# The bias product of a fused attention and expert layer moved behind batch 1's query transposes, and GpSimd's first rounding made to wait for the query remainders

## The chip, the cores and the metric

The kernel runs on the eight cores of one Trainium2 chip. Each core takes two of the sixteen batches (called 0 and 1 below) and has its own copy of all weights; the cores do not talk to each other. The metric is the time of one execution on the device in microseconds (us), that of the slowest core.

## What is computed

For each batch of 128 tokens with 256 features, cross attention over 128 context tokens, then a feed-forward layer with 128 experts that share 8 basis functions, of which the best four are weighed, and a shared expert:

```python
x = x + xattn(layernorm(x), ctx, ctx, Wc, bc)
x = x + ffn(layernorm(x), ...)

def xattn(q, k, v, Wc, bc):      # 16 heads of 16, keys and values in 4 groups
    scores = einsum('bghsd,bgtd->bghst', qh, kh) * scale
    out = einsum('bghst,bgtd->bghsd', softmax(scores), vh)
    return out @ Wc.T + bc

def ffn(x, ...):
    topk_p, topk_idx = top_k(softmax(xt @ w_router), 4)
    basis = silu(xt @ w_gate) * (xt @ w_up)           # T x 8 x 128
    mix = p / (sum(p) + EPS)                          # p: squared amplitudes of an expert
    out = sum of the chosen experts, each (mix * basis) @ w_down, weighed
    return out + (silu(xt @ shared_w_gate) * (xt @ shared_w_up)) @ shared_w_down
```

## The kernel before

There is no loop over tiles: all data fits, and every engine has its list of calls, written out by hand, one per helper. The order of these lists is the order of execution on the engine; semaphores tie the engines together. An argument n is the batch, h a half of the heads, v = 2h + p one of four units of a batch, c one of the two halves of the 256 features.

**Front (attention).** All large products are made from operands rounded to the fast 32-bit format, with a remainder beside each: `q_hi` (VectorE, L991) rounds the normalised queries, `q_lo` (VectorE, L998) takes the remainder, and `q_again` puts a second copy. `transpose_q(n, h)` (TensorE, L667) waits for both remainders of its half and for the copy. ScalarE or VectorE copies its result out of PSUM, `max_scores(n, v)` (L680) makes the scores whose maxima VectorE takes (`maxima`, L1029), `transpose_q_max(n, h)` (L694) brings these maxima beside the queries, and `scores(n, v)` (L709) makes the scores less their maximum, of which ScalarE takes the exponential (`exps`, L487). `values(n, h)` (L728) multiplies by the values, `transpose_values` (L736) turns the result, `reciprocal` and `divide` (L1034, L1039) normalise, `transpose_attn` (L742) and `project(n, p)` (L753) follow.

Two small chains feed it. `broadcast_bias` (L637) spreads the bias over the partitions by a product with one row of ones, into bank 7; `mean_of_bias` (ScalarE, L506) and `add_bias` (VectorE, L1004, one per batch) read it. `transpose_projection` (L646) turns `Wc` by four transposes, into the same bank 7, and so waits for both; `sum_projection` (L1010) and `evacuate_wcT` (L440) read it. `project` wants the second, `add_projection` (L1061) both.

**Back (experts).** `transpose_y(n)` (L761), `y_hi(n)` (ScalarE, L500) and `y_lo(n)` (VectorE, L1065) give the operands of `route(n)` (L771) and of all wide products (`gate`, `up`, `shared_in`, L789, each half a triple of matmuls with 512 columns). These want the weights split likewise: the rounded part `weight_hi(i)` comes from GpSimd for pieces 0 and 2 (L346) and from ScalarE for pieces 4, 1 and 3 (L519), the remainder `weight_lo(i, c)` always from GpSimd (L352). The rest is the choice of four experts on VectorE and ScalarE, the products with it, and the way down.

All loads are issued by SyncE in one list: x[0], context, x[1], bias, `Wc`, then the weights. TensorE begins with 18 products of ones (`keep_warm`, L632).

Of the kernel before, what the change touches and what calls it, by code (L numbers as in the profile page):

```python
# [29 lines left out]
P = 128  # L30
# [14 lines left out]
def build(nc, x, ctx_in, wc, bc, w_router, w_gate, w_up, w_down, amplitudes, expert_scale,  # L45
# [20 lines left out]
    with ExitStack() as stack:  # L66
# [109 lines left out]
        ps_w = bank[7]  # L176
        ps_pv = [bank[1], bank[7]]
# [138 lines left out]
        def _(pool):  # L316
# [80 lines left out]
            copy_values(0)  # L397
# [13 lines left out]
            weight_lo(2, 1)  # L411
            weight_lo(4, 0)
            weight_lo(4, 1)
            weight_lo(1, 0)
            rsqrt2(0)
            weight_lo(3, 0)
            split_down_lo()
            weight_lo(1, 1)
            rsqrt2(1)
            weight_lo(3, 1)  # L420
            split_shared_lo(0)
            sum_to_four(0)
            sum_to_two(0)
            sum_to_one(0)
            sum_first_half(1)
# [4 lines left out]
        def _(act):  # L430
# [72 lines left out]
            def mean_of_bias():  # L503

                act.wait_ge(bias_ps, 1)
                nc.scalar.activation(bias_share[:, :], ps_w[:, 0:D], ACT.Copy, scale=1.0 / D,  # L506
                                     accum_out=bias_mean[:, 0:1]).then_inc(bias_mean_done, 1)
# [64 lines left out]
            evacuate_kT(0)  # L572
            evacuate_qT(0, 1)
            evacuate_kT(1)
            normalize_second()
            mean_of_bias()
# [3 lines left out]
            exps(0, 0)  # L580
            exps(0, 1)
            evacuate_q_max(0, 1)
            evacuate_wcT()
            evacuate_values(0, 0)
            exps(0, 2)
            exps(0, 3)
            split_router_hi()
            evacuate_q_max(1, 0)
            evacuate_values(0, 1)
            evacuate_q_max(1, 1)  # L590
            evacuate_attnT(0, 0)
            exps(1, 0)
            evacuate_attnT(0, 1)
            exps(1, 1)
            exps(1, 2)
# [3 lines left out]
            square_amplitudes()  # L599
            weight_hi(4)  # L600
            evacuate_values(1, 1)
            weight_hi(1)
            evacuate_attnT(1, 0)
            evacuate_attnT(1, 1)
            split_down_hi()
            copy_logits(0)
            weight_hi(3)
            tanh_shared(0)
            y_hi(1)
            tanh(0, 1)  # L610
            copy_logits(1)
            exp_logits(0)
            tanh(0, 0)
            copy_chosenT(0)
            evacuate_sT(0)
            tanh_shared(1)
            split_shared_hi(0)
            exp_logits(1)
            evacuate_sT(1)
            tanh(1, 0)  # L620
            copy_chosenT(1)
            split_shared_hi(1)
            tanh(1, 1)
# [4 lines left out]
        def _(pe):  # L628
# [5 lines left out]
            def broadcast_bias():  # L634

                pe.wait_ge(bias_loaded, 16)
                nc.tensor.matmul(ps_w[:, 0:D], nc.const_aps.tensor(1.0, [1, P], F32), bias_row[:, :], start=True, stop=True  # L637
                                 ).then_inc(bias_ps, 1)
# [105 lines left out]
            def project(n, p):  # L744
# [3 lines left out]
                if p == 0:  # L748
                    if n == 0:
                        pe.wait_ge(qT_done[1][1], 2)  # L750
                    else:
                        pe.wait_ge(q_max_done[1], 4)
# [125 lines left out]
            keep_warm(18, bank[3])  # L878
# [7 lines left out]
            broadcast_bias()  # L886
            max_scores(0, 2)
            transpose_q_max(0, 0)
            transpose_q(1, 0)
            max_scores(0, 3)  # L890
            transpose_q(1, 1)
            scores(0, 0)
            transpose_projection()
            scores(0, 1)
            transpose_q_max(0, 1)
            max_scores(1, 0)
            max_scores(1, 1)
            values(0, 0)
            scores(0, 2)
            max_scores(1, 2)  # L900
            scores(0, 3)
            max_scores(1, 3)
            transpose_q_max(1, 0)
            transpose_values(0, 0)
            values(0, 1)
            transpose_attn(0, 0)
            transpose_q_max(1, 1)
            transpose_values(0, 1)
            scores(1, 0)
# [11 lines left out]
            gate(0, 1, 0)  # L921
# [4 lines left out]
            project(1, 0)  # L926
            shared_in(0, 0)
            project(1, 1)
            shared_in(0, 1)
            gate(0, 1, 1)  # L930
            transpose_y(1)
            gate(0, 0, 1)
            up(0, 0, 0)
            route(1)
            up(0, 1, 0)
            shared_in(1, 0)
            transpose_chosen(0)
            transpose_shared(0)
            shared_in(1, 1)
            mix_experts(0)  # L940
            up(0, 0, 1)
            up(0, 1, 1)
            gate(1, 0, 0)
            transpose_shared(1)
            gate(1, 0, 1)
            up(1, 0, 0)
            transpose_chosen(1)
            gate(1, 1, 0)
            mix_experts(1)
# [4 lines left out]
            transpose_mixed()  # L954
            up_quarter(1, 1, 0)
# [12 lines left out]
        def _(dve):  # L968
# [31 lines left out]
            def add_bias(n):  # L1000
# [3 lines left out]
                nc.vector.scalar_tensor_tensor(out=xcb[n][:, :], in0=ps_w[:, 0:D], scalar=bias_mean[:, 0:1], in1=xc[n][:, :],  # L1004
# [203 lines left out]
            q_lo(0, 0)  # L1208
            q_lo(0, 1)
            stats_of(1)  # L1210
            evacuate_qT_first(0)
            moments_of(1)
            evacuate_qT_first(1)
            variance(1)
            center(1)
# [6 lines left out]
            add_bias(0)  # L1222
            add_bias(1)
# [6 lines left out]
            mean_of_inputs(0)  # L1230
            maxima(1, 2)
            maxima(1, 3)
            reciprocal(0, 0)
            divide(0, 0)
            reciprocal(0, 1)
            divide(0, 1)
            add_projection(0)
# [87 lines left out]
```

## Time and profile before

| | us |
|---|---|
| median of 3 runs | 52.6 (52.48 to 53.31) |
| the profiled execution | 52.61 |
| its slowest core, first to last instruction | 50.8 |
| fastest core | 47.2 |
| busy on the slowest core: TensorE / VectorE / ScalarE / GpSimd | 45.0 / 33.7 / 28.1 / 28.4 |

The profile is one execution; its page shows the slowest core, here core 1. In a row of the timeline the first number is the start in us from the start of the span, the second how long the row lasts; then come the engine (PE is TensorE, PEld its loads of stationary operands, DVE is VectorE, ACT ScalarE, POOL GpSimd), the line of the program, the operation, what is written and read, and the number of instructions merged into the row. The end of a matmul is modelled, and following matmuls overlap, so the distance from start to start says what a group costs.

### The profile page before, as it was taken

The numbers are of one execution on the slowest core, as the hardware profiler recorded it, in microseconds if no ns is written. First come the engines' busy times: TensorE is split into PE (matmuls) and PEld (weight loads), VectorE is DVE, ScalarE is ACT, GpSimd is POOL, SyncE is SP. The second block draws the span as 40 slices with busy tenths as digits, with TensorE's granted clock in tenths as the row PEclk, the third lists the DMA queues.
The fourth block names the chain that finished last, engine by engine and source line by source line (L and its number), as shares of the span: only waits on it lengthen the run. The fifth ranks groups of instructions, "written<-read, shape, count | busy, mean of one in ns | idle before, by whom it ended". The sixth has DMA issues, their size and how long they took to land.

```text
span 50.8 us, 960 instructions; the slowest of 8 cores (47.2 to 50.8 us)
## 1 busy us (share of the span) xinstructions
PE 45.0 (89%) x267; PEld 35.0 (69%) x267; DVE 33.7 (66%) x122; ACT 28.1 (55%) x66; POOL 28.4 (56%) x38
## 2 busy tenths in 40 slices
PE   3997499999899998899899999997999999999700
PEld 3662488759699593774296887883887788999400
DVE  2972768889987797304354089799889987880520
ACT  4803760774395999696995775564672641502000
POOL 3103604369999975900059999998640088880000
PEclk9999999999999999999999999999999999999999
DMA  0425899999988300000000000000000000000032
GB/s 0 131 68 179 100 163 190 339 393 408 364 243 260 111 6 13 0 0 0 6 0 0 0 0 0 0 0 0 0 0 0 0 13 0 0 0 0 0 120 86
DMA packets 3734, 4.06 MB, mean 80 GB/s; under 512 B 785, under 2 KB 2706, under 8 KB 3730
## 3 DMA queue, kind: packets, MB, share of 16 engines
q1 hardware_dynamic: 3730, 4.01, 26.9%
q8 instruction: 2, 0.03, 0.3%
q14 instruction: 2, 0.02, 0.1%
HBM read 3.75 MB, written 0.26 MB: 79 GB/s over the span
## 4 chain that ended last, share of the span: by engine, by line
PE 63%; DVE 12%; ACT 6%; DMA 6%; issue 4%; POOL 2%; SPq 1%; ACTq 0%; POOLq 0%
PE bank L789 23%; PE bank L680 7%; DMA ctx_sb<-in_ctx 6%; PE bank L667 5%; ACT probs L487 4%; PE bank L709 3%; PE bank L870 3%; DVE q_parts L1029 3%; PE bank L694 2%; PE bank L728 2%; PE bank L637 2%; PE bank L858 2%; PE bank L753 2%; PE bank L875 2%; PE bank L771 2%
## 5 line engine op out<-in xcount | busy, mean ns | idle before, releaser
L352 POOL TENSOR_TENSOR w_lo<-w_all,w_hi 128x512 fp32r<-128x512 f32 x10 | 12.7, 1286 | 4.4 <-ACT w_hi L519 4.4
L789 PE MATMUL bank<-w_hi,yT_hi 128*128 128x512 f32 (+1 forms) x22 | 9.4, 428 | 0.0
L789 PE MATMUL bank<-w_hi,yT_lo 128*128 128x512 f32 (+1 forms) x22 | 8.2, 374 | 0.0
L789 PE MATMUL bank<-w_lo,yT_hi 128*128 128x512 f32 (+1 forms) x22 | 8.2, 374 | 0.0
L1029 DVE TENSOR_REDUCE q_parts<-bank 128x4 fp32r<-128x512 f32 x8 | 5.2, 686 | 0.9 <-PE bank L680 0.7
L487 ACT ACTIVATE probs<-bank 128x512 f32<-128x512 f32 x8 | 4.7, 599 | 1.2 <-PE bank L709 1.1
L680 PE MATMUL bank<-kT,qT 128*128 128x256 f32 x16 | 4.8, 407 | 0.1
L1147 DVE SCALAR_TENSOR_TENSOR bases<-bank,coeff,gated 128x128 f32<-128x128 f32 x16 | 4.5, 343 | 0.4 <-PE bank L789 0.4
L789 PEld LDWEIGHTS bank<-w_hi,yT_lo 128*128 128x128 f32 x22 | 4.1, 188 | 0.8
L632 PE MATMUL bank<-const-bfloat16-1.0 128*128 128x256 bf16 x18 | 4.0, 414 | 0.8 <-PEq L1312 0.8
L789 PEld LDWEIGHTS bank<-w_hi,yT_hi 128*128 128x128 f32 x22 | 4.2, 189 | 0.7 <-DVE bases L1147 0.2
L789 PEld LDWEIGHTS bank<-w_lo,yT_hi 128*128 128x128 f32 x22 | 4.2, 190 | 0.4
L709 PE MATMUL bank<-q_maxT,kT 128*128 128x256 f32 x16 | 4.1, 354 | 0.0
L680 PEld LDWEIGHTS bank<-kT,qT 128*128 128x128 f32 x16 | 3.4, 272 | 0.9 <-issue 0.9
L547 ACT ACTIVATE tanh_g<-bank,rstd 128x512 f32<-128x512 f32 x4 | 2.7, 686 | 2.1 <-PE bank L789 2.1
L346 POOL TENSOR_TENSOR w_hi<-w_all,const-float32-1.0 128x1024 fp32r<-128x1024 f32 x2 | 3.8, 1938 | 0.0
L632 PEld LDWEIGHTS bank<-const-bfloat16-1.0 128*128 128x128 bf16 x18 | 2.5, 142 | 1.8 <-issue 0.7
L476 ACT ACTIVATE qT<-bank 128x512 fp32r<-128x512 f32 x3 | 1.8, 598 | 2.9 <-PE bank L667 2.9
L709 PEld LDWEIGHTS bank<-q_maxT,kT 128*128 128x128 f32 x16 | 2.8, 222 | 0.8 <-issue 0.6
L519 ACT ACTIVATE w_hi<-w_all 128x1024 fp32r<-128x1024 f32 x3 | 3.2, 1069 | 0.0
L481 ACT ACTIVATE q_maxT<-bank 128x512 fp32r<-128x512 f32 x4 | 2.4, 596 | 1.2 <-PE bank L694 1.2
L998 DVE TENSOR_TENSOR q_parts<-normed,q_parts 128x128 fp32r<-128x128 f32 x4 | 2.9, 739 | 0.2 <-ACT normed L467 0.2
(133 smaller groups left out, 102.3 us busy)
## 6 DMA issues: line engine op xcount, KB each, us to landing
w_all<-in_L_ffn_w_gate SPq DMA_DIRECT2D x2, 512.0 KB, 7.6
w_all<-in_L_ffn_w_up SPq DMA_DIRECT2D x2, 512.0 KB, 8.9
rows<-in_x SPq DMA_DIRECT2D x2, 128.0 KB, 3.1
wc_sb<-in_L_xattn_Wc SPq DMA_DIRECT2D x1, 256.0 KB, 4.6
w_all<-in_L_ffn_shared_w_gate SPq DMA_DIRECT2D x1, 256.0 KB, 7.7
w_all<-in_L_ffn_shared_w_up SPq DMA_DIRECT2D x1, 256.0 KB, 8.7
down_sb<-in_L_ffn_shared_w_down SPq DMA_DIRECT2D x1, 256.0 KB, 7.4
out<-out_sb SPq DMA_DIRECT2D x2, 128.0 KB, 1.8
```

Of the source, the lines that this page charges most:

```text
L346: nc.gpsimd.tensor_tensor(piece(w_hi, i), piece(w_all, i), nc.const_aps.tensor(1.0, [P, KC, W], F32), ALU.mult).then_inc(w_hi_done[i], 1)
L352: nc.gpsimd.tensor_tensor(piece(w_lo, i)[:, c, :], piece(w_all, i)[:, c, :], f32(piece(w_hi, i)[:, c, :]), ALU.subtract).then_inc(w_lo_don ...
L487: nc.scalar.activation(probs[n][v][:, :, :].rearrange("t x s -> t (x s)"), ps_score[v % 2][:, :], ACT.Exp, scale=SCORE_SCALE).then_inc(pro ...
L519: nc.scalar.activation(piece(w_hi, i), piece(w_all, i), ACT.Copy).then_inc(w_hi_done[i], 1)
L547: nc.scalar.activation(tanh_g[half][n][:, :], ffn_bank(n, "gate", half)[:, :], ACT.Tanh, scale=rstd2[n][:, 1:2]).then_inc(tanh_done[half][ ...
L632: nc.tensor.matmul(dst[:, 0:W // 2], ones[:, 0:P], ones[:, 0:W // 2], start=True, stop=True)
L680: t = nc.tensor.matmul(ps_max[p][:, 2 * T * j:2 * T * (j + 1)], qT[n][:, h, 2 * p + j, :], kT[:, n, h, :, :].rearrange("r a t -> r (a t)") ...
L709: t = nc.tensor.matmul(ps_score[p][:, 2 * S * a:2 * S * (a + 1)], kT[:, n, h, a, :], q_maxT[n][:, h, 2 * p:2 * p + 2, :].rearrange("r j s ...
L789: t = nc.tensor.matmul(ffn_bank(n, what, half)[:, 0:width], l[n][:, c, :], r[:, c, col:col + width], start=(c == 0 and i == 0), stop=(c == ...
L998: nc.vector.tensor_tensor(q_place(n, h, 1), half_of(normed[n], h), f32(q_place(n, h, 0)), ALU.subtract).then_inc(q_lo_done[n], 2)
L1029: nc.vector.tensor_reduce(places[:, p, :, :, 3 * DH], ps_max[p][:, :].rearrange("s (j a t) -> s j a t", a=2, t=T), AX.X, ALU.max).then_inc ...
L1147: nc.vector.scalar_tensor_tensor(out=bases[n][:, k, :], in0=src, scalar=coeff[n][:, k:k + 1], in1=gated[half][n][:, i * I:(i + 1) * I], op ...
```

## The change

The diff does four things. (1) `broadcast_bias` gets bank 2 of its own (`ps_bias`), waits for batch 1's second query transposes to have been copied out of that bank, and stands after `max_scores(1, 0)`; `transpose_projection` stands where it was and waits no longer for the readers of the bias, only for the identity. (2) GpSimd's `weight_hi` waits for all remainders of batch 1's queries. (3) `mean_of_bias` and `add_bias` move back accordingly. (4) The lists of all engines but SyncE are in another order in many places. No instruction is added or taken away, and SyncE's list of loads is as it was.

```diff
+        ps_bias = bank[2]
@@ GpSimd
             def weight_hi(i):
                 pool.wait_ge(w_loaded[i], 16)
+                pool.wait_ge(q_lo_done[1], 4)
...
-            copy_values(0)
+            copy_values(1)
...
             weight_hi(0)
-            weight_hi(2)
-            copy_values(1)
-            weight_lo(2, 0)
+            copy_values(0)
             weight_lo(0, 0)
             weight_lo(0, 1)
+            weight_hi(2)
+            weight_lo(2, 0)
@@ TensorE
             def broadcast_bias():
                 pe.wait_ge(bias_loaded, 16)
-                nc.tensor.matmul(ps_w[:, 0:D], ...
+                pe.wait_ge(qT_done[1][1], 2)
+                nc.tensor.matmul(ps_bias[:, 0:D], ...
             def transpose_projection():
                 pe.wait_ge(wc_loaded, 16)
-                pe.wait_ge(bias_mean_done, 1)
-                pe.wait_ge(xcb_done, 2)
+                pe.wait_ge(ident_made, 1)
...
-            keep_warm(18, bank[3])
+            keep_warm(18, bank[5])
@@ VectorE
             q_lo(1, 1)
-            add_bias(0)
-            add_bias(1)
             maxima(0, 2)
...
+            maxima(1, 3)
+            add_bias(1)
+            add_bias(0)
             reciprocal(0, 1)
...
+            mix_powers()
             keep_four(0)
...
+            choose(0)
             moments2_of(1)
             shared_basis(0)
```

TensorE's list from the place of the bias product to the first products of batch 1's maxima (L637 is the bias product, L646 the projection's transposes, L667 and L694 transposes of queries, L680 and L709 the two kinds of scores). Before:

```order
L637 MATMUL bank<-bias_row,const-float32-1.0 128x256
L680 MATMUL bank<-kT,qT 128x256 x2
L694 MATMUL bank<-ident_r,q_parts 128x128 x4
L667 MATMUL bank<-ident_r,q_parts 128x128 x4
L680 MATMUL bank<-kT,qT 128x256 x2
L667 MATMUL bank<-ident_r,q_parts 128x128 x4
L709 MATMUL bank<-q_maxT,kT 128x256 x2
L646 MATMUL bank<-ident_f,wc_sb 128x128 x4
L709 MATMUL bank<-q_maxT,kT 128x256 x2
L694 MATMUL bank<-ident_r,q_parts 128x128 x4
L680 MATMUL bank<-kT,qT 128x256 x4
L728 MATMUL bank<-probs,v_ones 32x256 x4
```

And now, where each line number is two or three higher:

```order
L648 MATMUL bank<-ident_f,wc_sb 128x128 x4
L682 MATMUL bank<-kT,qT 128x256 x2
L696 MATMUL bank<-ident_r,q_parts 128x128 x4
L682 MATMUL bank<-kT,qT 128x256 x2
L669 MATMUL bank<-ident_r,q_parts 128x128 x8
L711 MATMUL bank<-q_maxT,kT 128x256 x4
L696 MATMUL bank<-ident_r,q_parts 128x128 x4
L682 MATMUL bank<-kT,qT 128x256 x2
L640 MATMUL bank<-bias_row,const-float32-1.0 128x256
L682 MATMUL bank<-kT,qT 128x256 x2
L711 MATMUL bank<-q_maxT,kT 128x256 x4
L730 MATMUL bank<-probs,v_ones 32x256 x4
```

The bias product has moved behind both query transposes and the first two `scores`; the projection's transposes stand in its place; the third and fourth `scores` of batch 0 now stand ahead of `values(0, 0)` (L730).

GpSimd's list from the copies of the queries to the remainder of the router (`w_hi` is the rounding of the weights, `w_lo` their remainder, `v_ones` the copy of the values). Before:

```order
L341 TENSOR_TENSOR q_parts<-q_parts,const-float32-1.0 128x2x4x16 x2
L346 TENSOR_TENSOR w_hi<-w_all,const-float32-1.0 128x2x512 x2
L336 COPY v_ones<-ctx_sb 128x4x16
L352 TENSOR_TENSOR w_lo<-w_all,w_hi 128x512 x3
L358 TENSOR_TENSOR router_lo<-router_sb,router_hi 128x256
```

And now:

```order
L342 TENSOR_TENSOR q_parts<-q_parts,const-float32-1.0 128x2x4x16 x2
L348 TENSOR_TENSOR w_hi<-w_all,const-float32-1.0 128x2x512
L337 COPY v_ones<-ctx_sb 128x4x16
L354 TENSOR_TENSOR w_lo<-w_all,w_hi 128x512 x2
L348 TENSOR_TENSOR w_hi<-w_all,const-float32-1.0 128x2x512
L354 TENSOR_TENSOR w_lo<-w_all,w_hi 128x512
```

The second rounding has moved behind the remainders of the first piece, and the copy that follows the first rounding is now batch 0's.

ScalarE's list up to the rounding of batch 1's `y` (`yT_hi`). Before, the piece ahead of it:

```order
L519 ACTIVATE w_hi<-w_all 128x2x512
L492 ACTIVATE valuesT<-bank 128x256
L519 ACTIVATE w_hi<-w_all 128x2x512
L496 ACTIVATE attnT<-bank 128x128 x2
L523 ACTIVATE down_hi<-down_sb 128x512
L532 ACTIVATE logits<-bank 128x128
L519 ACTIVATE w_hi<-w_all 128x2x512
L553 ACTIVATE tanh_s<-bank,rstd 128x256
L500 ACTIVATE yT_hi<-bank 128x256
```

And now, from batch 0's rounding to batch 1's:

```order
L502 ACTIVATE yT_hi<-bank 128x256
L494 ACTIVATE valuesT<-bank 128x256
L521 ACTIVATE w_hi<-w_all 128x2x512
L498 ACTIVATE attnT<-bank 128x128
L534 ACTIVATE logits<-bank 128x128
L498 ACTIVATE attnT<-bank 128x128
L521 ACTIVATE w_hi<-w_all 128x2x512 x2
L538 ACTIVATE bank,exp_sum<-logits,neg_top,rstd 128x128
L525 ACTIVATE down_hi<-down_sb 128x512
L549 ACTIVATE tanh_g<-bank,rstd 128x512
L555 ACTIVATE tanh_s<-bank,rstd 128x256
L502 ACTIVATE yT_hi<-bank 128x256
```

The exponential of batch 0's logits (L538) and one `tanh_g` (L549) now stand ahead of batch 1's `yT_hi`; both stood behind it.

## Rows read from the trace of the kernel before

**Rows 1.** Spans and mean granted TensorE clock of two cores.
```profile
core 1: 50.8 us, clock 0.999
core 3: 47.2 us, clock 1.000
```

**Rows 2.** Timeline of core 1, TensorE: start, duration, engine, line.
```profile
9.57 1.22 PE L637 MATMUL bank<-bias_row,const-float32-1.0 1*128 1x256 f32 x2
10.72 0.80 PE L680 MATMUL bank<-kT,qT 128*128 128x256 f32 x2
11.31 0.67 PE L694 MATMUL bank<-ident_r,q_parts 128*128 128x128 f32 x4
...
12.28 0.76 PE L680 MATMUL bank<-kT,qT 128*128 128x256 f32 x2
13.19 0.72 PE L667 MATMUL bank<-ident_r,q_parts 128*128 128x128 f32 x4
13.71 0.76 PE L709 MATMUL bank<-q_maxT,kT 128*128 128x256 f32 x2
14.26 1.05 PE L646 MATMUL bank<-ident_f,wc_sb 128*128 128x128 f32 x4
14.97 0.78 PE L709 MATMUL bank<-q_maxT,kT 128*128 128x256 f32 x2
...
16.91 0.64 PE L728 MATMUL bank<-probs,v_ones 128*32 128x256 f32 x8
...
25.48 0.30 PE L771 MATMUL bank<-router_hi,yT_hi 128*128 128x128 f32 x1
```

**Rows 3.** Timeline of core 1, VectorE and GpSimd.
```profile
10.79 2.29 DVE L998 TENSOR_TENSOR q_parts<-normed,q_parts 128x128 fp32r<-128x128 f32 x2 [0.23 <-ACT normed L467]
...
11.00 3.84 POOL L346 TENSOR_TENSOR w_hi<-w_all,const-float32-1.0 128x1024 fp32r<-128x1024 f32 x2
```

**Rows 4.** Timeline of core 3.
```profile
8.93 0.50 PE L680 MATMUL bank<-kT,qT 128*128 128x256 f32 x2
...
9.78 0.54 DVE L998 TENSOR_TENSOR q_parts<-normed,q_parts 128x128 fp32r<-128x128 f32 x2 [0.28 <-ACT normed L467]
...
10.82 3.75 POOL L346 TENSOR_TENSOR w_hi<-w_all,const-float32-1.0 128x1024 fp32r<-128x1024 f32 x2 [0.84 <-DMA w_all<-in_L_ffn_w_gate]
...
11.16 0.47 PE L709 MATMUL bank<-q_maxT,kT 128*128 128x256 f32 x2
...
13.37 0.64 PE L728 MATMUL bank<-probs,v_ones 128*32 128x256 f32 x8
...
21.93 0.30 PE L771 MATMUL bank<-router_hi,yT_hi 128*128 128x128 f32 x1
```

**Rows 5.** Core 2, busy time by stretch; the number before the last two is the clock.
```profile
10.00:12.00 2.00, 2.00 (x13) 1.99 (x12) 1.91 (x2) 1.10 (x4) 2.00 (x2) 0.50 0.94 298
...
14.00:16.00 2.00, 2.00 (x21) 1.66 (x20) 1.69 (x5) 1.49 (x4) 2.00 (x4) 0.87 0.94 294
```

**Rows 6.** Timeline of core 2, TensorE.
```profile
10.01 0.80 PE L680 MATMUL bank<-kT,qT 128*128 128x256 f32 x2
```

**Rows 7.** Core 5, busy time by stretch.
```profile
12.00:14.00 2.00, 2.00 (x23) 1.45 (x21) 1.52 (x5) 1.82 (x5) 2.00 (x2) 1.00 1.03 337
```

**Rows 8.** Timeline of core 1, ScalarE.
```profile
24.85 1.07 ACT L519 ACTIVATE w_hi<-w_all 128x1024 fp32r<-128x1024 f32 x1
25.80 0.40 ACT L492 ACTIVATE valuesT<-bank 128x256 f32<-128x256 f32 x1
...
31.50 0.39 ACT L500 ACTIVATE yT_hi<-bank 128x256 fp32r<-128x256 f32 x1 [0.45 <-PE bank L761]
```

**Rows 9.** Core 1, waits of TensorE's matmuls from 24 us to the end.
```profile
PE bank L778 <- DVE chosen L1110: 0.4, 1, 0.4
```

**Rows 10.** DMA issues: KB each, us from issue to landing.
```profile
wc_sb<-in_L_xattn_Wc SPq DMA_DIRECT2D x1, 256.0 KB, 4.6
```

**Rows 11.** The page's costliest groups: busy us, mean ns, idle before and its releaser.
```profile
L352 POOL TENSOR_TENSOR w_lo<-w_all,w_hi 128x512 fp32r<-128x512 f32 x10 | 12.7, 1286 | 4.4 <-ACT w_hi L519 4.4
```

More of the change, by code:

```diff
@@ L636, in broadcast_bias @@
                 pe.wait_ge(bias_loaded, 16)
-                nc.tensor.matmul(ps_w[:, 0:D], nc.const_aps.tensor(1.0, [1, P], F32), bias_row[:, :], start=True, stop=True
+                pe.wait_ge(qT_done[1][1], 2)
+                nc.tensor.matmul(ps_bias[:, 0:D], nc.const_aps.tensor(1.0, [1, P], F32), bias_row[:, :], start=True, stop=True
                                  ).then_inc(bias_ps, 1)
@@ L885, in _ @@
             max_scores(0, 1)
-            broadcast_bias()
+            transpose_projection()
             max_scores(0, 2)
             transpose_q_max(0, 0)
+            max_scores(0, 3)
             transpose_q(1, 0)
-            max_scores(0, 3)
             transpose_q(1, 1)
             scores(0, 0)
-            transpose_projection()
             scores(0, 1)
@@ L896, in _ @@
             max_scores(1, 0)
+            broadcast_bias()
             max_scores(1, 1)
+            scores(0, 2)
+            scores(0, 3)
             values(0, 0)
-            scores(0, 2)
             max_scores(1, 2)
-            scores(0, 3)
-            max_scores(1, 3)
             transpose_q_max(1, 0)
             transpose_values(0, 0)
+            max_scores(1, 3)
             values(0, 1)
             transpose_attn(0, 0)
+            scores(1, 0)
+            transpose_values(0, 1)
             transpose_q_max(1, 1)
-            transpose_values(0, 1)
-            scores(1, 0)
             scores(1, 1)
@@ L1262, in _ @@
             invert_powers()
+            reciprocal(1, 1)
+            divide(1, 1)
+            mean_of_inputs(1)
+            best_logits(0)
+            mix_powers()
+            keep_four(0)
+            negate_top(0)
+            mean_of_residual(1)
+            add_projection(1)
+            mark_four(0)
+            stats2_of(1)
+            gate_shared(0)
+            half_reciprocal(0)
+            y_lo(1)
+            choose(0)
+            moments2_of(1)
             shared_basis(0)
-            mix_powers()
-            variance2(1)
-            gate(0, 1)
-            choose(0)
             best_logits(1)
             gate(0, 0)
+            variance2(1)
+            guard_sum(0)
+            keep_four(1)
+            gate(0, 1)
+            half_reciprocal(1)
             negate_top(1)
-            guard_sum(0)
-            half_reciprocal(1)
             invert_sum(0)
+            mark_four(1)
             weigh(0)
+            choose(1)
+            for k in range(0 * HALF_K, (0 + 1) * HALF_K):
+                basis(0, k)
+            for k in range(1 * HALF_K, (1 + 1) * HALF_K):
+                basis(0, k)
+            guard_sum(1)
             gate_shared(1)
             shared_basis(1)
-            keep_four(1)
-            mark_four(1)
-            for k in range(0 * HALF_K, (0 + 1) * HALF_K):
-                basis(0, k)
-            choose(1)
-            for k in range(1 * HALF_K, (1 + 1) * HALF_K):
-                basis(0, k)
             gate(1, 0)
-            guard_sum(1)
             invert_sum(1)
```

121 lines of the change are left out of this document (53 added, 68 removed).

## Prediction

> **What bounds the kernel now.** I read the list of cores first, because the time is that of the slowest of eight. The profiled execution took 52.61 us; its slowest core, core 1, spans 50.8 us, so about 1.8 us lie around the span. It stands 0.01 us above the median of the three runs (52.6), so the sums below need no correction. The cores are far apart: 50.8 on core 1, 47.2 on core 3 [rows 1], with one program and equal work. So the next view is the timeline of core 1 beside that of core 3.
>
> The back half is the same on both. From `route(0)` (L771, 25.48 on core 1, 21.93 on core 3) to the end of the span it is 25.3 us on either core, and from `values(0,0)` (L728, 16.91 and 13.37) to `route(0)` it is 8.57 and 8.56 us [rows 2, 4]. In the back half TensorE is the bound: the view of waits shows one wait of a matmul, 0.4 us [rows 9]. So all 3.5 us between the cores arise before L728, and a saving before L728 or between L728 and L771 goes to the end one for one.
>
> Two things differ there. First, VectorE's remainders `q_lo(1, h)` (L998) take 2.29 us on core 1, with GpSimd's `weight_hi(0)` (L346) starting at 11.00 inside them, and 0.54 us on core 3, where L346 starts only at 10.82, after them [rows 3, 4]. So a large GpSimd instruction holds up this kind of VectorE instruction by 1.75 us. Second, the clock of TensorE. Core 2's rows show 0.50 granted, the lower level of 1.2 GHz, in 10 to 12 us, and its pair of L680 at 10.01 takes 0.80 us [rows 5, 6]; core 1's pair at 10.72 takes 0.80 us as well, core 3's at 8.93 only 0.50 [rows 2, 4]. So core 1 ran at 1.2 GHz there, although its mean clock on the page is 0.999. At that level TensorE itself is the bound of the front: on core 1 each group of [rows 2] starts as the one ahead ends, and of the 1.75 us of late remainders only 0.15 us appear as a gap (the L680 at 12.28 and its 0.76 us end at 13.04, `transpose_q(1,1)`, L667, starts at 13.19).
>
> **The change, part by part, on core 1.**
>
> *Order at the low clock.* Where `broadcast_bias` (L637) stood, at 9.57, `transpose_projection` now stands; between it and the first `scores` come L680, L694, L680 and two L667. From start to start, the rows of core 1 give L646 0.71 (14.26 to 14.97), L680 0.59 (10.72 to 11.31), L694 and a L667 together 0.97 (11.31 to 12.28), the other L667 0.52 (13.19 to 13.71) [rows 2]: 9.57 + 0.71 + 0.59 + 0.97 + 0.59 + 0.52 = 12.95 for the first `scores`, against 13.71. The projection's matrix lands 4.6 us after its issue [rows 10]; it is the fifth load of SyncE's list, and even issued at 4 us it would be in time. The 1.15 us of L637 (9.57 to 10.72) move to after `max_scores(1,0)`.
>
> *The wait on GpSimd.* `weight_hi(0)` now waits for `q_lo(1,1)`. I take core 3's 0.54 us for the two remainders: they end at 10.79 + 0.54 = 11.33. The second L667 wants them at 12.43; without the wait they would end at 13.08 and cost 0.6 us there, so in the new order the wait is worth 0.6 us, and in the old one it was worth 0.15. Its price: GpSimd starts L346 at 11.33, not 11.00. Behind it stand `copy_values(0)`, now after that rounding (11.33 + 1.92, half of 3.84, gives 13.25), which `values(0,0)` needs about 16, and the remainders L352. GpSimd later sits idle 4.4 us before an L352, for `w_hi` of ScalarE [rows 11], so 0.3 us vanish there. Cost nothing; with that cover gone, 0.3.
>
> *The clock.* Whether it rises earlier, no row can say. On core 2 it rose in 14 to 16 us (0.87), on core 5 it is 1.00 in 12 to 14 [rows 5, 7]; on core 1 it rose after the L709 at 14.97, whose pair still took 0.78 [rows 2]. What ran ahead of each rise was L667, L709 and L646 in close succession; L637 was not among it. The new order puts L646 and five other groups in one piece, 9.57 to 12.95, without L637 and without the gap at 13.04. Bounds: it rises at about 13.0, or at 16.5 as before. I take 13.0, because what has then run is nearest to what stood ahead of the rises.
>
> *From the first scores to `values(0,0)`.* At the high clock core 3 takes 2.21 us (11.16 to 13.37) for two L709, L646, L694, two L680 and their waits [rows 4]. New in it are L637, half of 1.15 us, 0.6, and two more L709 pairs (0.3 each: half of core 1's 0.55); L646 (half of 0.71) goes: 2.21 + 0.6 + 0.6 - 0.35 = 3.06, so `values(0,0)` starts at 16.0, 0.9 earlier.
>
> *From `values(0,0)` to `route(0)`.* The two L709 pairs no longer stand in these 8.57 us, so the second batch of exponentials starts 0.6 us earlier relative to it. New on VectorE are two `add_bias` (0.86 us), now between the last maxima and `reciprocal(0,1)`; this engine had been waiting for TensorE before that reciprocal, so they hide. I take 8.57 - 0.6 = 7.97; the bounds are 8.57, where the relay of exponentials, maxima and divisions sets the pace whatever TensorE has done, and 7.7, with one more pair's 0.3 off. `route(0)`: 24.0 against 25.48, a gain of 1.5.
>
> *The back half.* Same instructions, other order. The 0.4 us wait [rows 9] goes, since `choose(0)` now stands ahead of the shared basis. The new risk is ScalarE: eleven instructions stand between `y_hi(0)` and `y_hi(1)`, three of them roundings of weights at 0.95 us from start to start (24.85 to 25.80) [rows 8]; the other eight I put at 0.33 each, a little under the 0.40 that an L492 takes alone. 3 x 0.95 + 8 x 0.33 = 5.5 us, plus 0.6 in which `attnT(1,1)` is waited for, counted from about 0.4 ahead of `route(0)`: `y_hi(1)` starts 5.7 after `route(0)`. Before, it started 6.0 after (31.50 against 25.48), and no matmul waited for it [rows 9]; the same seven triples of L789 stand between the two `route` calls in both orders. So it fits with 0.3 us of slack. I count 0 for the back half, between -0.4 and +0.6.
>
> Sum for core 1: 50.8 - 1.5 = 49.3, with 1.8 around it 51.1. Cores that had the high clock and the late remainders gain up to 1.75 us and aren't the slowest.
>
> The Trainium skill's page "SBUF — State Buffer", section "SBUF: two separate sides", has VectorE and GpSimd take one shared pair of ports for a whole instruction, whoever starts first. By that rule the second L998 lasts to the end of the GpSimd instruction at 12.94, and the trace agrees (13.08). The sum would be the same by it, but it names a further place: `mix_powers` on VectorE now stands ahead of `add_projection(1)` and could stand behind a L352 (1.29 us at most), which the slack of `transpose_y(1)` takes.
>
> **The rivals.**
>
> *Clock as before (rises at about 16.5).* For it: core 2 has TensorE busy for 2.00 of the 2 us from 10 to 12, at 0.50, and rose only in 14 to 16 [rows 5]. Against it: L637 ran there until 10.01. Then after 12.95 come, at the low clock, two L709 (1.1), L694 (0.5), L680 (0.59), L637 (1.15): 16.3; then three pairs (0.9): `values(0,0)` at 17.2, `route(0)` at 25.15. A gain of 0.3: 52.3.
>
> *Slower: the clock rises later than before.* The place is the swap: a matmul leaves the front, transposes come in. Against it: L646 stood in what ran ahead of the rises. Each us at 1.2 GHz that was at 2.4 costs up to half a us; staying low to the `values(0,1)` (about 19.2) costs 1.35 on top of the 52.3 of the rival above: 53.7. It decides from a rise after 19.2. The skill's page "TensorE: Matmul & The Clock Gate", section "Part 4: PE-mode transpose", says that transposes do not count as a busy TensorE as matmuls do; by that rule this rival holds.
>
> *A new wait in the back half.* ScalarE's queue to `y_hi(1)` runs over by 0.5 to 1 us: beyond 0.3 us of slack each us goes to the end. 51.1 + 0.2 to 0.7: 51.3 to 51.8.
>
> *More than the sum.* The clock rises 0.4 us earlier still (0.2 gained), the stretch L728 to L771 is 7.7 (0.3) and the back half gives its 0.4: 50.2.
>
> **How the numbers follow.** A measurement of this kernel tells about 2% from no change: faster is under 51.55, slower over 53.65. Forecast 0.50 (50.5 to 51.5); clock as before 0.24 (52.0 to 52.7); new wait 0.12, half of it still under 51.55; slower 0.08 (53.7); more than the sum 0.06 (50.2). Faster: 0.50 + 0.06 + 0.06 = 0.62, less 0.02 for a sum that is off, 0.60; slower 0.08; within 2% 0.32. The range is 50.1 to 52.7; it leaves out the slower case and the edges.
>
> **What would show it.** Right: L998 at 0.3 us each on every core, the first `scores` of core 1's kind at 13.0, the pairs after it at 0.3 to start with, L728 at 16, L771 at 24.0 and 25.3 us from there to the end. Wrong: pairs of 0.55 until 16.5 (second rival) or 19 (slower); a matmul L771 of batch 1 that waits for ScalarE's `yT_hi`; or a distance L728 to L771 over 8.6, which would say that `mean_of_bias` and `add_bias` have come onto the chain.

## The result, and the profile after

The changed kernel takes 50.29 us (median of 6 runs, 49.57 to 52.70) against 52.70 (52.48 to 53.31); the ratio is 0.9445, 95% interval 0.933 to 0.956. The ratio is taken without the executions in which several cores lost time at a lower granted clock, while the medians take them in. The forecast was 51.1, so the direction was right, and the gain was larger than the 1.5 of the sum: 2.4 us by the medians, and 2.9 by the ratio, which puts the changed kernel at 49.7 beside the 52.6 of the prediction, below its range of 50.1 to 52.7. The profiled execution took 49.98 us, with a slowest core of 47.8.

The list of cores of the changed kernel (span, mean granted TensorE clock), the view of [rows 1]:

```profile
core 1: 47.6 us, clock 0.964
...
core 3: 45.6 us, clock 1.000
core 4: 47.8 us, clock 0.964
core 5: 45.5 us, clock 1.000
```

The cores still differ, but by 2.3 us instead of 3.6. TensorE's timeline on core 4, which answers to [rows 2] (L648 is the projection's transposes, L640 the bias product, L682, L711, L730, L773 stand for L680, L709, L728, L771 of before):

```profile
6.28 0.50 PE L657 MATMUL bank<-ident_r,k_parts 128*128 128x128 f32 x4 [1.59 <-POOL k_parts L331]
...
8.13 0.76 PE L682 MATMUL bank<-kT,qT 128*128 128x256 f32 x2 [0.27 <-DVE qT L1023]
...
9.71 1.05 PE L648 MATMUL bank<-ident_f,wc_sb 128*128 128x128 f32 x4
10.41 0.78 PE L682 MATMUL bank<-kT,qT 128*128 128x256 f32 x2
10.99 0.58 PE L696 MATMUL bank<-ident_r,q_parts 128*128 128x128 f32 x4
11.41 0.47 PE L682 MATMUL bank<-kT,qT 128*128 128x256 f32 x2
11.71 0.79 PE L669 MATMUL bank<-ident_r,q_parts 128*128 128x128 f32 x8
12.34 0.72 PE L711 MATMUL bank<-q_maxT,kT 128*128 128x256 f32 x4
...
15.37 0.64 PE L730 MATMUL bank<-probs,v_ones 128*32 128x256 f32 x8
...
23.21 0.30 PE L773 MATMUL bank<-router_hi,yT_hi 128*128 128x128 f32 x1
```

L682 takes 0.76 at 8.13, 0.78 at 10.41 and 0.47 at 11.41: the clock was low from about 7.9 and rose at about 11.3, behind the transposes of the projection. The busy time by stretch of this core shows it (the number before the last two is the clock), beside [rows 5]:

```profile
8.00:10.00 2.00, 1.87 (x10) 1.91 (x11) 1.57 (x6) 1.04 (x3) 0.67 (x2) 0.50 0.95 266
10.00:12.00 2.00, 2.00 (x16) 2.00 (x15) 2.00 (x6) 0.78 (x3) 1.09 (x3) 0.67 1.04 330
12.00:14.00 2.00, 2.00 (x19) 1.75 (x17) 1.77 (x6) 2.00 (x5) 2.00 (x3) 1.00 1.04 347
```

VectorE's second remainders and GpSimd's first rounding on core 4, in answer to [rows 3], and the page's row for GpSimd's remainders, in answer to [rows 11]:

```profile
10.75 0.71 DVE L1000 TENSOR_TENSOR q_parts<-normed,q_parts 128x128 fp32r<-128x128 f32 x2
11.61 1.90 POOL L348 TENSOR_TENSOR w_hi<-w_all,const-float32-1.0 128x1024 fp32r<-128x1024 f32 x1 [0.29 <-DVE q_parts L1000]
L354 POOL TENSOR_TENSOR w_lo<-w_all,w_hi 128x512 fp32r<-128x512 f32 x10 | 12.6, 1284 | 0.3 <-ACT w_hi L521 0.3
```

The pair takes 0.71 us instead of 2.29, and 0.27 to 0.51 each on all eight cores. GpSimd's idle 4.4 us ahead of the remainders is 0.3 now, and nothing waits for it. The first transposes of k (L655 before, L657 now) start when a core's data is there, which differs by core and by run. So I count the stages from there:

| stage | before, core 1 | after, core 4 | before, core 3 | after, core 3 |
|---|---|---|---|---|
| first transpose of k at | 5.79 | 6.28 | 5.46 | 4.77 |
| to the first `scores` | 7.92 | 6.06 | 5.70 | 5.21 |
| to `values(0,0)` | 3.20 | 3.03 | 2.21 | 3.16 |
| to `route(0)` | 8.57 | 7.84 | 8.56 | 7.84 |
| to TensorE's last product (L875, L877) | 21.51 | 20.80 | 21.45 | 20.81 |
| to the end of the span | 3.8 | 3.8 | 3.8 | 3.8 |

Core 3 had the high clock in both. From k to `route(0)` it needs 16.21 us instead of 16.47: at 2.4 GHz the new front order is worth only 0.3 us. Core 4 needs 16.93 where core 1 needed 19.69. These two late cores arrived differently (core 1 was low from its first transpose of k, core 4 fell behind it), but over the five longest cores now it is 16.7 to 17.0, and over the six longest before 18.7 to 19.9. So most of the front's gain is clock. And every core gains 0.7 between `route(0)` and the last product. (On cores 0 and 1 the stretch behind that product is 0.5 us longer, 4.3; no run was made on that.)

### The profile page after: what moved, and what is told of

Its sections match the earlier page's. It is cut to its first block, busy times and chain, and to the rows that moved or that the text cites. A ratio compares the mean times of both kernels' runs of the same rounds, so it can differ in the third digit from the quotient of the medians.

```text
span 47.8 us, 963 instructions; the slowest of 8 cores (45.5 to 47.8 us)
## 1 busy us (share of the span) xinstructions
PE 41.9 (88%) x267; PEld 33.1 (69%) x267; DVE 31.6 (66%) x122; ACT 27.8 (58%) x66; POOL 28.2 (59%) x38
## 4 chain that ended last, share of the span: by engine, by line
PE 72%; DMA 8%; DVE 7%; issue 3%; POOL 2%; ACT 1%; SPq 1%; ACTq 0%; POOLq 0%
PE bank L791 30%; DMA ctx_sb<-in_ctx 8%; PE bank L682 7%; PE bank L711 4%; PE bank L755 4%; PE bank L730 4%; PE bank L669 3%; PE bank L773 3%; PE bank L872 3%; DVE q_parts L1031 2%; PE bank L860 2%; PE bank L877 2%; DVE xcb L1006 2%; PE bank L648 2%; PE bank L696 1%
## 5 line engine op out<-in xcount | busy, mean ns | idle before, releaser
L682 PE MATMUL bank<-kT,qT 128*128 128x256 f32 x16 | 4.7, 384 | 0.3 <-DVE qT L1023 0.3
L682 PEld LDWEIGHTS bank<-kT,qT 128*128 128x128 f32 x16 | 3.0, 237 | 1.1 <-issue 0.7
L549 ACT ACTIVATE tanh_g<-bank,rstd 128x512 f32<-128x512 f32 x4 | 2.7, 684 | 1.7 <-PE bank L791 1.7
L711 PE MATMUL bank<-q_maxT,kT 128*128 128x256 f32 x16 | 3.6, 317 | 0.0
L377 POOL TENSOR_TENSOR rstd<-var,neg_half 128x2 f32<-128x2 f32 x2 | 1.4, 697 | 3.0 <-DVE var L1083 3.0
L382 POOL TENSOR_TENSOR sum<-bases 128x512 f32<-128x512 f32 x1 | 1.3, 1302 | 2.7 <-DVE bases L1149 2.7
L711 PEld LDWEIGHTS bank<-q_maxT,kT 128*128 128x128 f32 x16 | 2.4, 190 | 0.5 <-issue 0.4
```

Of the source, the lines that this page charges most:

```text
L549: nc.scalar.activation(tanh_g[half][n][:, :], ffn_bank(n, "gate", half)[:, :], ACT.Tanh, scale=rstd2[n][:, 1:2]).then_inc(tanh_done[half][ ...
L682: t = nc.tensor.matmul(ps_max[p][:, 2 * T * j:2 * T * (j + 1)], qT[n][:, h, 2 * p + j, :], kT[:, n, h, :, :].rearrange("r a t -> r (a t)") ...
L711: t = nc.tensor.matmul(ps_score[p][:, 2 * S * a:2 * S * (a + 1)], kT[:, n, h, a, :], q_maxT[n][:, h, 2 * p:2 * p + 2, :].rearrange("r j s ...
```

## The experiments

All times are medians; the kernel before ran beside each on the same chip, with 52.7 to 52.9 us. Where the record has no interval for a run, the range of its times stands there.

### Halves and the wait

"Front" means every engine's list up to the first route product (TensorE), the roundings of batch 0's `y` (ScalarE, VectorE) and the router's remainder (GpSimd); "back" is what follows.

**The wait alone:**

```diff
 def weight_hi(i):            # kernel before
     pool.wait_ge(w_loaded[i], 16)
+    pool.wait_ge(q_lo_done[1], 4)
```

> The kernel before with one line more: GpSimd's weight_hi waits for the query remainders of batch 1. Theory (the low clock of TensorE hides most of the late remainders on the slowest cores): L998 falls from about 2 us to 0.3 us on every core; cores that ran at 2.4 GHz there gain 1 to 1.7 us, the slowest ones, at 1.2 GHz, 0.2 to 0.4; the time is 52.3 to 52.6, ratio 0.99 to 1.0. Rival (the late remainders are the main cost, and the gap they leave is what holds the clock down): ratio 0.97 or lower, and the stretch at 1.2 GHz ends before 14 us on all cores.

Measured: 52.83 us, ratio 1.0025 (0.998 to 1.007). The remainders take 0.28 to 0.39 us on all cores, and it gives nothing. On core 2 (span 50.6), TensorE stays at the low clock to `values(0,0)`:

```profile
12.46 0.76 PE L681 MATMUL bank<-kT,qT 128*128 128x256 f32 x2
13.01 0.67 PE L668 MATMUL bank<-ident_r,q_parts 128*128 128x128 f32 x4
13.48 0.76 PE L710 MATMUL bank<-q_maxT,kT 128*128 128x256 f32 x2
```

The gap of 0.15 us at 13.04 is closed, as the working had it for the old order.

**The changed kernel without the wait:** the same line taken out.

> The changed kernel without GpSimd's wait for the remainders. Theory (the wait is worth 0.6 us at 1.2 GHz, and up to 1.7 us at 2.4 GHz, in the new order): L1000's second one of batch 1 takes about 2 us wherever the weights have landed by then, the gap ahead of transpose_q(1,1) is 0.6 to 1.4 us, the time 0.6 to 1.4 us above the changed kernel's 50.3, 50.9 to 51.7, ratio 0.965 to 0.98. Rival (it also brings back the long stretch at 1.2 GHz): 52.5, ratio 1.0. Rival (the wait buys nothing since TensorE is the bound): ratio 0.945.

Measured: 50.21 us, ratio 0.948 (0.939 to 0.957), the time of the changed kernel. The remainders still take 0.28 to 0.52 us each: the new order already keeps them ahead of GpSimd's rounding.

**New front, old back, and the reverse:** each engine's list cut at the points above, functions and wait as in the kernel that gives the front.

```diff
 route(0)                     # front_only: new list up to here
-transpose_values(1, 1)
+gate(0, 1, 0)                # and the old one from here
```

> The changed kernel's lists up to route(0) on TensorE, y_hi(0) on ScalarE, y_lo(0) on VectorE and the router's remainder on GpSimd, then the lists of the kernel before. Theory (front and back add up): the gain of the changed kernel less the 0.7 us of the back half: 50.9 to 51.2, ratio 0.96 to 0.97; route(0) to the end back at 25.3 us. Rival (the back half's order gives nothing by itself, its 0.7 us come from the earlier start of the chains behind the front): ratio 0.945 as with the whole change.

> The other half: the lists of the kernel before up to the same places, then those of the changed kernel. Theory: route(0) to the end 24.6 us instead of 25.3, the time 52.0, ratio 0.985 to 0.99. Rival: no gain (ratio 1.0), as ScalarE's longer queue to y_hi(1) meets a front that delivers late.

Measured: new front 50.95 us, 0.966 (0.958 to 0.973), and 21.5 us from `route(0)` to TensorE's last product, as before. New back 52.67, 1.0025 (0.997 to 1.008), where I had expected 0.7 us of gain. Its trace shows why: from the first to the second route product it took 7.80 to 7.83 us instead of 7.2, since my cut had put `stats2_of(0)` and `moments2_of(0)` at the head of VectorE's back half, ahead of batch 1's divisions, and TensorE waited for `attn` (core 1):

```profile
PEld bank L742 <- DVE attn L1039: 0.7, 2, 0.4
```

So the cut, not the order, was measured. The mended run has these two and `square_amplitudes` at their new, earlier places:

> The kernel before with the new order behind the first route product alone, as in the earlier run of the back half, but with the squares on ScalarE and the second statistics of batch 0 on VectorE at their new, earlier places. In the earlier run these stood at the head of the back half, and the interval from the first to the second route product was 7.8 us instead of 7.2, because batch 1's attention came late from VectorE. Theory (the new back order is worth 0.7 us on every core, most of it the wait of the chosen transpose): first route product to the end 24.6 us instead of 25.3 on every core, time 52.0 to 52.2, ratio 0.985 to 0.99. Rival (the 0.7 us need the new front, since late cores run into them in another state): 25.2 us and 1.0 again.

Measured: 51.72 us, ratio 0.972 (0.956 to 0.989). From `route(0)` to TensorE's last product it is 20.8 us, and 8.36 us instead of 8.57 from `values(0,0)` to `route(0)` on the cores at the high clock. By the traces the back half is worth 0.7 us with the old front as with the new one.

Most of it, 0.53 on core 1, is the wait for the chosen transpose. TensorE's timeline of the kernel before, core 1 (L778 is `transpose_chosen`):

```profile
34.52 0.40 PE L789 MATMUL bank<-w_hi,yT_lo 128*128 128x512 f32 x1
35.28 0.33 PE L778 MATMUL bank<-ident_f,chosen 128*128 128x128 f32 x1 [0.37 <-DVE chosen L1110]
```

An L789 starts 0.23 us after the one before it; the L778 starts 0.76 after it, 0.53 lost. In the changed kernel the same transpose (L780) follows `route(1)` at once:

```profile
31.02 0.28 PE L773 MATMUL bank<-router_hi,yT_lo 128*128 128x128 f32 x1
31.13 0.29 PE L780 MATMUL bank<-ident_f,chosen 128*128 128x128 f32 x1
```

### The swap and the clock

**The swap undone, the rest of the change kept:**

```diff
-ps_bias = bank[2]
+ps_bias = bank[7]
 max_scores(0, 1)
-transpose_projection()
+broadcast_bias()
...
 scores(0, 0)
+transpose_projection()
```

with the waits of both and the places of `mean_of_bias` and `add_bias` as before.

> The changed kernel with the swap undone alone: the bias product back between the first score maxima, projection's transposes behind the first `scores`, with their readers; every other order new. Theory (the swap carries the front's gain): the time goes back to the 52.7 of before less the 0.7 us of the back half and about 0.3 us, 51.7 to 52.0, ratio about 0.98, and late cores are at 1.2 GHz to about 16 us again. Rival (the lists of ScalarE, VectorE and GpSimd carry it): 50.2 to 50.7, ratio 0.95 to 0.96, low stretches over by about 12 us.

**The projection's transposes back at their old place, the bias product left at its new one:** nothing stands in the swap's place.

> The changed kernel with projection's transposes alone back at their old place behind the first `scores`, so that nothing stands in the place of the one-row product. Theory A (the transposes are what brings the clock back early): late cores stay at 1.2 GHz longer, to 13 us or beyond, and the time is 51.0 to 51.8, ratio about 0.975. Theory B (the one-row product's absence is enough): the clock and the time are as in the changed kernel, 50.2 to 50.6, ratio 0.95 to 0.96.

Measured: 51.84 us, 0.988 (0.975 to 1.001), for the first; 51.82 (51.28 to 54.57) for the second. Both lose 1.5 us against the changed kernel. The busy times by stretch of core 0 of the first:

```profile
10.00:12.00 2.00, 2.00 (x11) 1.73 (x10) 1.86 (x6) 0.84 (x3) 1.51 (x2) 0.50 1.03 267
12.00:14.00 2.00, 2.00 (x14) 2.00 (x13) 0.96 (x2) 1.58 (x4) 2.00 (x3) 0.50 0.99 320
14.00:16.00 2.00, 1.80 (x14) 1.60 (x13) 1.46 (x4) 1.14 (x3) 2.00 (x3) 0.88 1.07 324
```

and of core 4 of the second:

```profile
10.00:12.00 2.00, 2.00 (x15) 2.00 (x14) 1.85 (x4) 0.92 (x2) 1.68 (x2) 0.50 1.04 340
12.00:14.00 2.00, 2.00 (x12) 2.00 (x11) 0.46 (x1) 1.34 (x3) 2.00 (x4) 0.50 1.03 385
14.00:16.00 2.00, 2.00 (x11) 1.44 (x10) 1.14 (x4) 1.51 (x4) 2.00 (x3) 0.71 1.03 338
```

Both stay at 1.2 GHz until behind 14 us, for about 6.8 us in all, as core 2 did before. With the transposes there, the low stretches that start at 7 to 8 us last about 3.4. The profiled execution of the second is the longest of its four, 54.57 us: its core 3 was low from its first transpose of k, still took 0.78 for a pair of L682 at 20.54, and spans 52.4. What held it there is open. Taking the one-row product away is not enough: without the four transposes in its place the clock rises late. What it is in TensorE's work that brings the rise forward no run shows.

**The swap alone, in the old lists.** In the first run of it VectorE stood 3.8 us at the mean of batch 0's inputs, which needs the mean of the bias, ahead of batch 1's maxima; the second has that call behind `add_bias`.

> The kernel before with the swap alone: projection's transposes in the place of the bias product, the bias product behind batch 1's query transposes (in its own bank), and the readers of both moved with them; all else in the old order, no wait on GpSimd. So far the new front order as a whole is worth 1.8 us of the median. Theory (the swap carries it: the stretch at 1.2 GHz on a late core ends earlier when TensorE has the transposes instead of the one-row product between the first score maxima): on the slowest cores the first `scores` comes 6.1 to 7.7 us after the first transpose of k instead of 7.9, and no core is at 1.2 GHz beyond about 12 us; time 51.0 to 51.5, ratio about 0.97. Rival (the order of ScalarE's and VectorE's front lists carries it, the swap only takes 0.3 us of work off the front): low stretches to about 16 us as before, time 52.2 to 52.6, ratio 0.99 to 1.0.

> The kernel before with the swap alone, mended: batch 0's mean of inputs on VectorE, which needs the mean of the bias, now stands behind the sum with the bias (in the first run of the swap alone VectorE stood 3.8 us at it, ahead of batch 1's maxima). In that run two late cores (0 and 7) were at 1.2 GHz for about 4 us and then at 2.4, where the kernel before and the one with the swap undone show 6.8 us stretches. Theory (the swap shortens the low stretch, in the old order too): low stretches on the way to the first `scores` of 3 to 4 us, first route product at most 18 us after the first transpose of k, time 51.2 to 51.8, ratio 0.97 to 0.985. Rival (the old order needs the new lists to profit; the bias's readers are late again): 52.5 or more, 1.0 or above.

Measured: 57.66 us, 1.093 (1.087 to 1.099), for the first: the sinking of one producer makes every reader that stands early in its queue a stall. The mended one takes 54.76 us (54.49 to 56.18), 2 us slower than before. Its cores fall into two groups. Cores 1, 3, 4 and 6 span 47.1 to 47.3 and have short remainders; cores 0, 5 and 7 span 50.4 to 52.7 and have late ones (core 2, with short ones, spans 48.7). Core 5, VectorE, GpSimd and TensorE:

```profile
10.67 2.29 DVE L999 TENSOR_TENSOR q_parts<-normed,q_parts 128x128 fp32r<-128x128 f32 x2 [0.23 <-ACT normed L468]
10.87 3.84 POOL L347 TENSOR_TENSOR w_hi<-w_all,const-float32-1.0 128x1024 fp32r<-128x1024 f32 x2
11.51 0.47 PE L681 MATMUL bank<-kT,qT 128*128 128x256 f32 x2
13.06 0.51 PE L668 MATMUL bank<-ident_r,q_parts 128*128 128x128 f32 x4 [1.09 <-issue]
13.41 1.12 PE L710 MATMUL bank<-q_maxT,kT 128*128 128x256 f32 x4
...
14.79 0.76 PE L681 MATMUL bank<-kT,qT 128*128 128x256 f32 x2
```

The clock had risen (0.47 at 11.51), so TensorE now reaches the place where the remainders are late; it stands 1.09 us, and falls to 1.2 GHz again (0.76 at 14.79), for several us. What cost the kernel before 0.15 us costs about 3 here.

**The mended swap with the wait.**

> The kernel before with the mended swap and the wait on GpSimd. Theory (the late remainders made the second low stretch): no 1.98 us remainder, no idle 1.1 us of TensorE ahead of batch 1's second query transposes, no stretch at 1.2 GHz behind 12 us; cores like core 2 of the swap alone, spans 47.2 to 49.0, time 50.8 to 51.5, ratio 0.965 to 0.98, where the wait without the swap gave 1.0025 and the swap without the wait 1.04. Rival (the bias's readers are late in the old lists whatever the remainders do): second low stretches stay and the time is 53 or more.

Measured: 51.75 us, ratio 0.981 (0.976 to 0.986); no late remainder, and the slowest cores span 49.4 and 49.6. So the wait is worth 3 us with the swap and nothing without it. And beside the wait alone (ratio 1.0025) the swap is worth 1.1 us in the old lists: it needs the wait to show its gain.

### ScalarE's order against the wait

Why has the changed kernel no late remainders even without the wait? In its ScalarE list one eviction has moved:

```diff
 evacuate_kT(0)
-evacuate_kT(1)
 evacuate_qT(0, 1)
+evacuate_kT(1)
 normalize_second()
```

This one call moved back, without and with the wait:

> The changed kernel without its wait, and on ScalarE the eviction of batch 1's key transposes back behind that of batch 0's second query half (one call moved). Theory (ScalarE's order decides when batch 1's normalized rows are there, and so whether the remainders start ahead of GpSimd's first rounding): 1.98 us remainders on the late cores as in the kernel before, TensorE waits about 1 us for them, time 51.5 to 54, ratio 0.98 to 1.03. Rival (the remainders keep clear for another reason, GpSimd's list or the DMA of the weights): as without the wait, 50.0 to 50.5, ratio 0.95.

> The same with the wait, as in the changed kernel. Theory: the remainders are 0.5 us on every core, time 50.1 to 50.8, ratio 0.95 to 0.96: the wait is worth the difference to the run without it, 1 us or more. Rival: the same time as without it.

Measured: 53.72 us (52.01 to 55.22) without, 50.25 (49.47 to 50.40) with the wait. Without it four of eight cores have a remainder of 1.98 us. Core 1:

```profile
10.06 2.39 DVE L999 TENSOR_TENSOR q_parts<-normed,q_parts 128x128 fp32r<-128x128 f32 x2
10.36 1.94 POOL L347 TENSOR_TENSOR w_hi<-w_all,const-float32-1.0 128x1024 fp32r<-128x1024 f32 x1
12.55 0.51 PE L668 MATMUL bank<-ident_r,q_parts 128*128 128x128 f32 x4 [0.78 <-issue]
```

The remainders work on the rows that ScalarE normalises (`normalize_second`), and the moved eviction stood right ahead of that call. On core 1 the normalising starts 0.97 us after the start of the eviction `evacuate_qT(0, 1)` here (8.44 to 9.41) and 0.50 after it in the changed kernel (8.30 to 8.80). The new ScalarE order and the wait each remove the same collision, and one is enough. Without either, the median lies 0.8 us above the 52.88 of the kernel before, though the two ranges overlap.

### The warm-up

In the changed kernel the cores that reached the first transpose of k right behind the 18 warm-up products (4.8 us) never fell, and those that stood idle ahead of it did (1.59 us on core 4). More warm-up products cover that idle stretch:

```diff
-keep_warm(18, bank[5])
+keep_warm(24, bank[5])
```

> The changed kernel with 24 instead of 18 warm-up products, nothing else. The cores whose first transpose of k came 4.8 us into the span, right behind the warm-up, never fell to 1.2 GHz in the changed kernel; those that stood 0.8 to 1.6 us behind the warm-up did. Theory (that idle stretch decides): with the warm-up about 0.7 to 1.2 us longer late cores hardly fall; the slowest core's span is 47.0 to 47.5 instead of 47.8, early cores lose up to 0.7; time 49.4 to 50.0, ratio to before 0.94. Rival (the clock falls for what TensorE does behind the first transposes): low stretches stay, and the warm-up delays, time 50.3 to 51.0.

> The changed kernel with 30 instead of 18 warm-up products. Theory (the idle stretch ahead of the first transpose of k decides): no core falls to 1.2 GHz ahead of the first `scores`; the first transpose of k is at 6.0 to 7.2 on all cores by the length of the warm-up, and the span 46.9 to 48.0 on all of them (40.8 us from there on, as on core 3); time 49.1 to 50.2. Rival: low stretches stay, and all is later by up to 1 us, 51 or more.

> The kernel before with 30 instead of 18 warm-up products. If the clock is what made its late cores slow (7.9 us from the first transpose of k to the first `scores` against 5.7 at full clock, and another 0.9 us behind it), the longer warm-up alone gives about half of what the change gives: slowest span 48.5 to 49.5 instead of 50.8, time 50.5 to 51.5, ratio 0.96 to 0.975. Rival (late GpSimd remainders and the one-row product make the clock fall anyway, further on, as on cores 0, 5 and 6 of the profile of before): 52.3 to 53.5, ratio 1.0 or more.

> The changed kernel with 24 warm-up products and without the wait. With 24 products and the wait it took 49.04, and no core fell to 1.2 GHz. If the wait only guards against a collision that the order avoids, the time is the same within 0.3 us, 48.8 to 49.3, ratio 0.93. If the wait protects some cores, one or two show a 1.98 us remainder and a low stretch, and the time is 50 or more.

Measured: 49.04 us with 24, ratio 0.931 (0.924 to 0.937); 49.53 with 30, 0.942 (0.938 to 0.946); 48.64 with 24 and without the wait, 0.921 (0.915 to 0.927), the fastest version. The mean clocks and spans of its kin with the wait are nearly even:

```profile
core 0: 46.2 us, clock 1.000
...
core 7: 46.8 us, clock 1.000
```

No core is seen to fall ahead of its first `scores`. 24 are better than 30. With 30 the first transpose of k stands at 6.72 us on core 2 (span 47.0), where none stands later than 5.94 with 24; but the longest core, core 1 (47.3), had it at 5.59, and TensorE stood 1.0 us there ahead of a product with the values, for ScalarE's exponentials. Which of the two costs the 0.5 us was not tested. The kernel before gains nothing from 30 (53.09 us, 52.54 to 53.45), as the rival had it: its clock falls further on. Core 2 there, TensorE:

```profile
9.01 0.69 PE L637 MATMUL bank<-bias_row,const-float32-1.0 1*128 1x256 f32 x2
...
10.93 0.72 PE L667 MATMUL bank<-ident_r,q_parts 128*128 128x128 f32 x4 [0.33 <-issue]
11.45 0.76 PE L680 MATMUL bank<-kT,qT 128*128 128x256 f32 x2
12.83 0.72 PE L667 MATMUL bank<-ident_r,q_parts 128*128 128x128 f32 x4 [0.62 <-issue]
```

It arrives at the high clock, passes the one-row product, waits a little for the queries, and is at 0.76 per pair by 11.45; then it waits for the late remainders. A warm start lasts only as far as the work behind it keeps it.

## Why the prediction was right or wrong

- **Order at the low clock.** Forecast: first `scores` 7.16 us after the transpose of k (12.95 on core 1). On core 4 of the profiled execution it was 6.06, because this core arrived at the high clock and was low for 3.4 us only. Cores that were low from their first transpose, as core 1 was before, took 5.94 (core 6 of the profiled execution) to 6.91 us (core 1 of the run without the wait). Core 6 of that run took 6.78 (6.33 to 13.11), then `values(0,0)` came at 16.14 and `route(0)` at 23.96, where the forecast had 16.0 and 24.0. It started 0.5 us later than core 1 before, so these two hits are partly luck; the start-to-start sum holds for a core that stays low to about 13.
- **The clock.** "I take 13.0": right on that core, which was slow until then and not after; 1.7 us too late on core 4 of the profiled execution, where the rise at 11.3 lies outside both bounds of the prediction. This step failed, and it is worth 0.6 us: the first `scores` at 12.34 instead of 12.95. TensorE on core 6 of the run without the wait:

```profile
11.71 0.76 PE L681 MATMUL bank<-kT,qT 128*128 128x256 f32 x2
12.27 1.01 PE L668 MATMUL bank<-ident_r,q_parts 128*128 128x128 f32 x8
13.11 0.71 PE L710 MATMUL bank<-q_maxT,kT 128*128 128x256 f32 x4
13.66 0.45 PE L695 MATMUL bank<-ident_r,q_parts 128*128 128x128 f32 x4
13.95 0.47 PE L681 MATMUL bank<-kT,qT 128*128 128x256 f32 x2
```

And on core 6 of the profiled execution, low from its first transpose at 5.58, the clock rose earlier still, while the transposes ran:

```profile
9.22 0.90 PE L648 MATMUL bank<-ident_f,wc_sb 128*128 128x128 f32 x4
9.88 0.48 PE L682 MATMUL bank<-kT,qT 128*128 128x256 f32 x2
```

Between the two bounds the earlier one was the right side: that the transposes of the projection stood in what ran ahead of the rises, and the one-row product did not, was the clue, and taking the transposes out again brought the late rise back. The "clock as before" rival (52.3) is what the runs without the swap show (51.8, with the back half's 0.7 in it). The slower rival falls for the changed kernel, although one of its six executions took 52.70 us, with a core of 50.6 at a mean clock of 0.932: long low stretches became rare, they are not gone. The rule of the Trainium skill's page "TensorE: Matmul & The Clock Gate", "Part 4: PE-mode transpose", by which transposes do not keep TensorE busy as matmuls do, ranks the swap the other way; here four transposes (L648) in place of a one-row product went with low stretches of 3.4 us instead of 6.8, and with the transposes taken out of that place they were 6.8 again.
- **The wait.** Wrong. "In the new order the wait is worth 0.6 us" took the new lists to leave the remainders where they were. They don't: the moved eviction on ScalarE keeps them clear, and the wait is worth nothing (50.21 against 50.29). Where the collision does occur with the swap, 0.6 was far too small: it is 3 us, since the idle stretch takes the clock down again. That it gives nothing in the old order, and costs nothing, was right.
- **From the first scores to `values(0,0)`**: 3.06 forecast, 3.03 measured. **To `route(0)`**: 7.97 forecast, 7.84 measured on every core; 0.13 of the gain.
- **The back half.** This is the term that failed most: "I count 0 for the back half". It is -0.7, outside the -0.4 to +0.6 given. I had the 0.4 us wait in hand and set it to nothing against a risk on ScalarE that did not come: `y_hi(1)` started 6.1 us after `route(0)` (5.7 forecast), and no matmul of core 4 waits from 20 us to the end. And the wait's row undersized the loss: 0.37 idle, but 0.53 from start to start.
- **The sum.** Forecast 49.3 + 1.8, measured 47.8 + 2.2 on the profiled execution (49.98). The 1.5 us between the two spans are the back half put at 0 (0.7), the clock's rise put at 13.0 (0.6) and the stretch to `route(0)` (0.13), and 0.4 more around the span took part of it back. So the front went the way that was forecast, by more than the sum gave it. The 0.6 us that the prediction gave to the wait are no part of the gain: the gap that it was to prevent is not there without it either.

## What to carry to other kernels

Where cores that run one program differ by several us, find the stretch at 1.2 GHz first and ask what each edit puts ahead of the rise; here an equal list of work was worth 0.3 us at full clock and 2 to 3 on the late cores. A wait that looks worthless alone may be what another edit depends on: test the two together and apart, and look whether a third edit already does its work. And measure a stall from start to start, since the idle time that a row names is less than what it costs.

## What the runs showed that I had not expected

- An idle stretch of 1.09 us in the front, at 13 us, was followed by another stretch at 1.2 GHz that lasted past 18 us, and took the run with the swap alone to 54.76 us.
- The late remainder is all or nothing: 1.975 to 1.992 us on each core that has it, 0.27 to 0.52 where it does not. Which it is hangs on whether the second remainder or GpSimd's rounding starts first, and the two starts often lie within 0.2 us, so cores of one run differ.
- 18 warm-up products, which end as the earliest cores' transposes come, leave the latest core idle for 1.6 us; six more gave 1.2 us (50.29 to 49.04), as much as half of the whole change.
- The mean clock in the list of cores can read 1.000 on a core that was at 1.2 GHz for over 6 us of its front (core 6 of the run without the wait: L681 takes 0.76 at 11.71). The durations of like matmuls tell it.
